# The feed-forward of a hybrid block, by halves of the tokens, with hidden units in pairs on the partitions

**Profiler page.** The page is one execution under the profiler, slowest core; times in us unless marked ns, Lnnn a source line. Parts: engine busy times, 40 slices in busy tenths (PEclk is TensorE's granted clock), DMA queues, the critical chain, the costliest instruction groups (busy, mean ns, idle before and its releaser), DMA issues. The chain is left out here.

```text
span 593.5 us, 5355 instructions; the slowest of 8 cores (583.6 to 593.5 us)
## 1 busy us (share of the span) xinstructions
PE 467.0 (79%) x1788; PEld 166.4 (28%) x1788; DVE 487.8 (82%) x478; ACT 278.9 (47%) x421; POOL 250.6 (42%) x184
## 2 busy tenths in 40 slices
PE   1945699999999999878666696778669676877787
PEld 1520022222222222343322232223213222322543
DVE  7249978988988971478789999999999999999464
ACT  1420167778778789415374433454335422332051
POOL 2550650002202000044157586766747676661070
PEclk9975589999999999889897888999989999999958
DMA  8367483032030000000069300000000000000002
GB/s 211 66 162 216 116 194 77 16 71 60 17 73 11 14 21 18 1 0 0 1 187 299 91 0 1 0 1 1 1 1 0 0 0 1 1 0 0 1 0 71
DMA packets 25563, 29.68 MB, mean 50 GB/s; under 512 B 7888, under 2 KB 21104, under 8 KB 25152
## 3 DMA queue, kind: packets, MB, share of 16 engines
q1 hardware_dynamic: 25536, 29.35, 19.0%
HBM read 21.99 MB, written 5.41 MB: 46 GB/s over the span
## 5 line engine op out<-in xcount | busy, mean ns | idle before, releaser
L1079 POOL TENSOR_TENSOR scan_in<-scan_dtx,scan_b 128x1024 f32<-128x1024 f32 x63 | 147.9, 2355 | 65.8 <-DVE scan_h L1147 58.1
L533 DVE TENSOR_REDUCE attn_maxima<-attn_p 128x1 f32<-128x1024 f32 x128 | 149.9, 1217 | 26.2 <-PE attn_p L697 24.0
L619 ACT ACTIVATE attn_probs<-attn_p 128x512 f32<-128x512 f32 x256 | 132.6, 624 | 66.0 <-PE attn_p L709 51.8
L1147 DVE TENSOR_TENSOR_SCAN scan_h<-scan_decay,scan_in 128x1024 f32<-128x1024 f32 x64 | 146.4, 2288 | 4.9 <-ACT scan_decay L1250 1.2
L1344 PE MATMUL scan_y_sum<-scan_hc,const_ident 128*128 128x512 f32 x256 | 135.9, 657 | 1.1 <-DVE y L1163 1.1
L1250 ACT ACTIVATE scan_decay<-y,const_a 128x1024 f32<-128x1024 f32 x64 | 71.6, 1118 | 137.8 <-DVE scan_h L1147 135.8
L1332 PE MATMUL scan_c_wide<-scan_c,const_pick 48*128 48x512 bf16 x128 | 25.8, 400 | 65.3 <-DVE scan_hc L1156 60.1
L1156 DVE TENSOR_TENSOR scan_hc<-scan_h,scan_c_wide 128x1024 f32<-128x1024 f32 x64 | 76.5, 1195 | 0.5 <-PE scan_c_wide L1332 0.5
L695 PE MATMUL attn_p<-attn_k,attn_q_lo 64*128 64x512 bf16 x128 | 54.9, 431 | 20.6 <-DVE attn_maxima L533 11.1
L723 PE MATMUL attn_p<-attn_probs,attn_v 128*32 128x512 f32 x512 | 69.1, 612 | 0.9 <-ACT attn_probs L619 0.8
L1344 PEld LDWEIGHTS scan_y_sum<-scan_hc,const_ident 128*128 128x128 f32 x256 | 45.5, 198 | 49.8 <-issue 48.7
(11 more groups left out here) (168 smaller groups left out, 509.6 us busy)
## 6 DMA issues: line engine op xcount, KB each, us to landing
scan_b<-b_rows SPq DMA_DIRECT2D x3, 2048.0 KB, 18.1
qk_parts<-attn_parts SPq DMA_DIRECT2D x16, 256.0 KB
attn_q_lo<-qk_parts SPq DMA_DIRECT2D x24, 128.0 KB, 3.1
attn_q_hi<-qk_parts SPq DMA_DIRECT2D x24, 128.0 KB, 3.4
attn_k<-qk_parts SPq DMA_DIRECT2D x24, 128.0 KB, 5.1
scan_b<-b_rows SPq DMA_DIRECT2D x4, 512.0 KB, 6.4
const_x<-x SPq DMA_DIRECT2D x2, 512.0 KB, 6.7
out<-const_x SPq DMA_DIRECT2D x4, 256.0 KB, 2.2
```

The lines of the kernel that those rows point to most:

```text
L533: nc.vector.tensor_reduce(maxima[i][:, c:c + 1], psM[m % 2][:, :], AX.X, ALU.max, negate=True)\
L619: nc.scalar.activation(probs[s % 2][:, h, :], psT[BANK[GH * s + h]], ACT.Exp, scale=SCALE)\
L1079: nc.gpsimd.tensor_tensor(ins[:, n % NU, :], dtx[:, d % NDX, :], bb[:, s, :], ALU.mult).then_inc(in_ready, 1)
L1147: nc.vector.tensor_tensor_scan(h[:, n % NST, :], decays[:, n % NDEC, :], ins[:, n % NU, :], 0.0, ALU.mult, ALU.add).then_inc(scanned, 1)
```

**Timings so far.**

- time, median of 3 runs: 595.5 us
- the profiled execution's own time: 595.31 us
- its span on the slowest core (core 6): 593.5 us
- spans of all cores: 583.6 to 593.5 us
- busy: TensorE, VectorE, ScalarE, GpSimd: 467.0, 487.8, 278.9, 250.6 us
- first feed-forward, from its first instruction to its last: 246.0 to 283.0 us
- second feed-forward, from its first instruction to its last add: 552.3 to 591.0 us

**Task.**

```python
M, INNER = 64, 16
def ffn(x, Win, bin_, W1, b1, W2, b2, Wout, bout):       # x: 1024 x 256 per core, float32
    s = jnp.einsum('btd,dm->btm', x, Win) + bin_          # 64 units per token
    h = jax.nn.relu(s[..., None] * W1 + b1)               # 16 hidden values per unit
    g = jnp.einsum('btmh,mh->btm', h, W2) + b2
    return jnp.einsum('btm,md->btd', g, Wout) + bout
...
x = x + attention(layernorm(x))
x = x + ffn(layernorm(x), ...)
x = x + selective_scan(layernorm(x))
x = x + ffn(layernorm(x), ...)
```

**Change tried.** The units are projected twice, onto partitions 0 to 63 and 64 to 127 (the weight matrix stands twice side by side), so a tile of 512 tokens holds hidden value j on the lower partitions and j+8 on the upper. Each half of the tokens has eight such tiles: ScalarE makes the even ones as relu(w1 s + b1), VectorE the odd ones as max(w1 s, -b1), whose missing w2 b1 is put into the bias of g. TensorE weights all of them with 128x64 matrices that also fold j and j+8 together, even tiles into PSUM rows 0 to 63, odd ones into 64 to 127; ScalarE adds the bias, and the expansion contracts over 128 rows with Wout standing twice. The halves follow each other with their own tiles and PSUM rows. The constants are loaded with 17 transfers where there were 24, and GpSimd builds eight 128x64 matrices where it built four 128x128, and the bias of g.

```diff
-DVE_SUMS, PE_WEIGHS = (1, 2, 4, 5, 7, 8, 10), (0, 3, 6, 9)
-DVE_MAKES, POOL_MAKES = (11, 12, 13), (14, 15)
-PILE = (0, 11, 3, 14, 12, 6, 13, 15, 9)
+PAIRS = INNER // 2
+ACT_PAIRS, DVE_PAIRS = (0, 2, 4, 6), (1, 3, 5, 7)
...
-        self.win = sb("win", [P, CB, M])
-        self.cols = sb("cols", [P, 2, 1])
-        self.w1, self.b1, self.w2 = (sb(n, [P, INNER]) for n in ("w1", "b1", "w2"))
-        self.w2_diag = sb("w2_diag", [P, len(PE_WEIGHS), P])
-        self.wout = [sb(f"wout{h}", [P, D]) for h in range(2)]
+        self.win = sb("win", [P, CB, P])
+        self.cols = sb("cols", [P, 2])
+        self.w1, self.b1, self.w2 = (sb(n, [P, PAIRS]) for n in ("w1", "b1", "w2"))
+        self.minus_b, self.g_terms = (sb(n, [P, PAIRS]) for n in ("minus_b", "g_terms"))
+        self.g_bias = sb("g_bias", [P, 1])
+        self.folded = sb("folded", [P, M])
+        self.w2_diag = sb("w2_diag", [P, PAIRS, M])
+        self.wout = sb("wout", [P, D])
...
-                for n, j in enumerate(PE_WEIGHS):
-                    nc.gpsimd.tensor_scalar(const.w2_diag[:, n, :], const.ident[:, :], const.w2[:, j:j + 1], 0.0,
+                cols, half = const.cols, const.ident[:, M:P]
+                nc.gpsimd.tensor_tensor(const.folded[:, :], const.ident[:, 0:M], half, ALU.add).then_inc(diag_ready, 1)
+                nc.gpsimd.tensor_scalar(const.minus_b[:, :], const.b1[:, :], -1.0, 0.0, ALU.mult, ALU.add)\
+                    .then_inc(diag_ready, 1)
+                nc.gpsimd.tensor_tensor(const.g_terms[:, :], const.w2[:, :], const.b1[:, :], ALU.mult)\
+                    .then_inc(diag_ready, 1)
+                for n, j in enumerate(DVE_PAIRS):
+                    pool.wait_ge(diag_ready, DB + 3 + n)
+                    so_far = cols[:, 1:2] if n == 0 else const.g_bias[:, :]
+                    nc.gpsimd.tensor_tensor(const.g_bias[:, :], so_far, const.g_terms[:, j:j + 1], ALU.add)\
+                        .then_inc(diag_ready, 1)
+                for j in range(PAIRS):
...
-        s = st.sb("s", [P, HALF])
-        hidden = [st.sb(f"hidden{i}", [P, HALF]) for i in range(RELUS)]
-        made = {units: [st.sb(f"{who}_unit{i}", [P, HALF]) for i in range(MADE)]
-                for who, units in (("dve", DVE_MAKES), ("pool", POOL_MAKES))}
-        g = st.sb("g", [P, HALF])
+        hidden = [st.sb(f"hidden{h}", [P, PAIRS, HALF]) for h in range(2)]
+        s = [st.sb(f"s{h}", [P, HALF]) for h in range(2)]
+        g = [st.sb(f"g{h}", [P, HALF]) for h in range(2)]
         ps = [begun_sum if i == 0 and begun else st.ps(f"p{i}", [P, PAIR]) for i in range(4)]
-        psX, psU, psOut = ps[2:4], ps[0], ps[0:2]
-        psG = psX[0][:, 0:HALF]
+        psX, psOut = ps[2:4], ps[0:2]
+        psU, psG = ([pair[:, n * HALF:(n + 1) * HALF] for pair in psX] for n in range(2))
...
-        def make_unit(engine, queue, units, n):
-            j, tile = units[n], made[units][n % MADE][:, :]
-            queue.wait_ge(s_ready, 1)
-            if n >= MADE:
-                queue.wait_ge(piled, PILE.index(units[n - MADE]) + 1)
-            engine.tensor_scalar(tile, s[:, :], const.w1[:, j:j + 1], const.b1[:, j:j + 1], ALU.mult, ALU.add)\
-                .then_inc(linear[units], 1)
-            queue.wait_ge(linear[units], n + 1)
-            engine.tensor_scalar(tile, tile, 0.0, const.w2[:, j:j + 1], ALU.max, ALU.mult).then_inc(unit_made[units], 1)
...
-            for n in range(len(POOL_MAKES)):
-                make_unit(nc.gpsimd, pool, POOL_MAKES, n)
...
-            for h in range(2):
+            def add(h):
                 for n in range(2):
                     dve.wait_ge(mixed, 2 * h + n + 1)
                     tiles = x[:, h * HT + 2 * n:h * HT + 2 * n + 2, :]
                     nc.vector.tensor_tensor(tiles, tiles, two_tiles(ps[h], n), ALU.add).then_inc(added, 1)
-                dve.wait_ge(added, 2 * (h + 1))
-                norm.statistics(nc, dve, h, x)
-            for h in range(2):
-                norm.scale(nc, dve, h, x)
+            add(0)
+            dve.wait_ge(added, 2)
+            norm.statistics(nc, dve, 0, x)
+            add(1)
+            norm.scale(nc, dve, 0, x)
+            dve.wait_ge(added, 4)
+            norm.statistics(nc, dve, 1, x)
+            norm.scale(nc, dve, 1, x)
+            def make(h):
+                dve.wait_ge(s_ready, h + 1)
+                for j in DVE_PAIRS:
+                    nc.vector.tensor_scalar(hidden[h][:, j, :], s[h][:, :], const.w1[:, j:j + 1], const.minus_b[:, j:j + 1],
+                                            ALU.mult, ALU.max).then_inc(dve_hidden, 1)
+            make(0)
             dve.wait_ge(norm.transposed, 2 * CB)
             nc.vector.tensor_copy(xnT[:, CB - 1, HALF:T], psX[1][:, (CB - 1) * HALF:CB * HALF]).then_inc(copied_last, 1)
-            def add_unit(n):
-                j = DVE_SUMS[n]
-                dve.wait_ge(relu_ready, j + 1)
-                terms, weight = hidden[j % RELUS][:, :], const.w2[:, j:j + 1]
-                if n == 0:
-                    ins = nc.vector.tensor_scalar(g[:, :], terms, weight, const.cols[:, 1, :], ALU.mult, ALU.add)
-                else:
-                    dve.wait_ge(summed, n)
-                    ins = nc.vector.scalar_tensor_tensor(g[:, :], terms, weight, g[:, :], ALU.mult, ALU.add)
-                ins.then_inc(summed, 1)
-            for n in range(len(DVE_SUMS)):
-                if n % 2 == 0 and n // 2 < len(DVE_MAKES):
-                    make_unit(nc.vector, dve, DVE_MAKES, n // 2)
-                add_unit(n)
-            dve.wait_ge(summed, len(DVE_SUMS))
-            dve.wait_ge(piled, len(PILE))
-            nc.vector.tensor_tensor(g[:, :], g[:, :], psG, ALU.add).then_inc(summed, 1)
+            make(1)
...
-            for h, c in [(h, c) for h in range(2) for c in range(CB)][:-1]:
+            def copy(h, c):
                 act.wait_ge(norm.transposed, CB * h + c + 1)
                 nc.scalar.activation(xnT[:, c, h * HALF:(h + 1) * HALF], psX[h][:, c * HALF:(c + 1) * HALF], ACT.Copy)\
                     .then_inc(copied, 1)
-            act.wait_ge(units_ready, 1)
-            nc.scalar.activation(s[:, :], psU[:, 0:HALF], ACT.Identity, bias=const.cols[:, 0, :]).then_inc(s_ready, 1)
-            act.wait_ge(s_ready, 1)
-            for j in range(len(DVE_SUMS) + len(PE_WEIGHS)):
-                if j - RELUS in DVE_SUMS:
-                    act.wait_ge(summed, DVE_SUMS.index(j - RELUS) + 1)
-                elif j - RELUS in PE_WEIGHS:
-                    act.wait_ge(piled, PILE.index(j - RELUS) + 1)
-                nc.scalar.activation(hidden[j % RELUS][:, :], s[:, :], ACT.Relu, bias=const.b1[:, j:j + 1],
-                                     scale=const.w1[:, j:j + 1]).then_inc(relu_ready, 1)
+            def make(h):
+                act.wait_ge(units_ready, h + 1)
+                nc.scalar.activation(s[h][:, :], psU[h], ACT.Identity, bias=const.cols[:, 0:1]).then_inc(s_ready, 1)
+                act.wait_ge(s_ready, h + 1)
+                for j in ACT_PAIRS:
+                    nc.scalar.activation(hidden[h][:, j, :], s[h][:, :], ACT.Relu, bias=const.b1[:, j:j + 1],
+                                         scale=const.w1[:, j:j + 1]).then_inc(act_hidden, 1)
+            for c in range(CB):
+                copy(0, c)
+            make(0)
+            copy(1, 0)
+            make(1)
+            for h in range(2):
+                act.wait_ge(piled, h + 1)
+                nc.scalar.activation(g[h][:, :], psG[h], ACT.Identity, bias=const.g_bias[:, :]).then_inc(g_ready, 1)
...
-            for h in range(2):
-                norm.transpose(nc, pe, h, const.ident, psX[h])
-            pe.wait_ge(added, 2)
-            for c in range(CB):
-                for h in range(2):
+            def project(h):
+                for c in range(CB):
                     if h * CB + c < 2 * CB - 1:
                         pe.wait_ge(copied, CB * h + c + 1)
                     else:
                         pe.wait_ge(copied_last, 1)
-                    mm = nc.tensor.matmul(psU[h * M:(h + 1) * M, 0:HALF], const.win[:, c, :],
-                                          xnT[:, c, h * HALF:(h + 1) * HALF], start=c == 0, stop=c == CB - 1)
-            mm.then_inc(units_ready, 1)
-            for n, j in enumerate(PILE):
-                if j in PE_WEIGHS:
-                    pe.wait_ge(relu_ready, j + 1)
-                    weight, terms = const.w2_diag[:, PE_WEIGHS.index(j), :], hidden[j % RELUS]
-                else:
-                    units = DVE_MAKES if j in DVE_MAKES else POOL_MAKES
-                    pe.wait_ge(unit_made[units], units.index(j) + 1)
-                    weight, terms = const.ident[:, :], made[units][units.index(j) % MADE]
-                nc.tensor.matmul(psG, weight, terms[:, :], start=n == 0, stop=n == len(PILE) - 1).then_inc(piled, 1)
-            pe.wait_ge(s_ready, 1)
-            pe.wait_ge(added, 4)
-            pe.wait_ge(summed, len(DVE_SUMS) + 1)
```

(63 more changed lines are left out.)

**Effect.** The kernel now needs 0.53% more time.

The changed kernel takes 598.39 us (median) against 595.17 us for the kernel before beside it: the ratio is 1.0053, with an interval from 1.0036 to 1.0069. It is slower by 3.2 us. The medians are of all eight executions of each kernel; the ratio leaves out the slow ones, one of the kernel before (609 us) and two of the changed kernel (623 us, the cores of one die at a mean granted clock of 0.80 to 0.84).

The account below looks back on a forecast made before the run. No engine bounds the two feed-forwards, only the length of each chain of waiting steps; 1.7 us saved in the first and 1.2 us in the second, together 2.9 us, gave 592.6 us, range 589.3 to 596.5.

Parts of the forecast that it names:

- VectorE's order: First feed-forward: VectorE scales the first half before the second half's statistics, giving 1.4 us back; second half's scaling later by about as much.
- the overlap of the column groups: Weighting: 16 matmuls instead of 9 overlap in pairs, like eight input-projection records in 2.48 us where one after another takes 4.
- The clock in the first stage: First feed-forward taken at full speed; clock 0.62 only in the second's projections, up to 2 us more each.
- VectorE slowed by GpSimd: First feed-forward: GpSimd's bias add may delay the first half's tiles from 266.7 to 268.3; stage 282, or 280.4 without it.
- The first half's weighting: First feed-forward: last copy and second projection follow the tiles, to 270.7; only a later four tiles' weighting is counted, 1.8 us.
- the hand-overs between engines: First feed-forward after the second projection: steps added end to end, such as g 0.7, expansion 1.9, add 0.7.
- the sum: First feed-forward, added step by step from the first half's units at 262.9 to the last add: 282, against 283.0.
- The prediction's own way to a slower kernel: Second stage: TensorE at half speed through first weighting and both projections, or column groups not overlapping: about 598 us; slower 0.19.

**Why the prediction was wrong.**

The prediction was 592.6 us, 2.9 us faster; the change is 3.2 us slower (598.39 against 595.17 us, ratio 1.0053). It had the first feed-forward 1.7 us and the second 1.2 us shorter; in the medians over the cores the first came out 2.9 us longer (40.1 against 37.2) and the second 0.25 us longer (35.15 against 34.9). The main cause is two costs that the change puts on the chain of the feed-forwards. The projection of the first half's units runs on a TensorE at half clock, in the first feed-forward on all eight cores and in the second on three or four of them; and in both feed-forwards the first half's tiles on VectorE are held up by GpSimd's add of the output bias. In both profiles of the changed kernel the slowest core, which sets the time, had the slow projection in both feed-forwards. On one chip the changed kernel stood at 1.0067 of the kernel before; with a few unread matmuls that keep TensorE busy ahead of that projection at 1.0011, with the bias add put behind the tiles at 1.0027, and with both at 0.9971 (590.2 us, the kernel before 592.2).

**VectorE's order, and the overlap of the column groups: right.** VectorE's scaling of the first half follows GpSimd's deviations by 0.04 us, where it came 1.46 us behind them before. Four matmuls of the weighting in alternating column groups took 1.94 us, and 3.65 us where the order made them follow each other in one group; with that order the kernel stood at 1.015 of the kernel before (602.6 against 592.8 us), without it at 1.005 and 1.007.

**The clock in the first stage: the step that failed most.** The prediction took the first feed-forward at full speed, and added slow projections in the second alone; the granted clock of 0.62 that it had for the second is that of core 6 of the kernel before, one of two cores out of eight whose second feed-forward was slow (38.7 against 34.9 us). The first stage's projection was slow too, on all eight cores of a repeated profile of the changed kernel: 3.4 to 3.75 us where it takes 1.96 us at a granted clock of 1.00 (2.4 GHz). On core 0 of the first profile TensorE stood idle ahead of it for 2.35 us, did eight small transposes in 1.46 us and stood idle for 1.13 us again; the granted clock of the four microseconds around the projection was 0.58, and 0.50 on the slowest core of the repeated profile, which is the level of 1.2 GHz. The kernel before has its low clock at about the same place (core 6, transposes and window):

```profile
259.90 3.60 PE L124 MATMUL ffn_p<-const_ident,ffn_xn 128*128 128x128 f32 x16 [3.24 <-DVE ffn_xn L116]
...
260.00:264.00 4.00, 4.00 (x19) 2.98 (x20) 2.65 (x8) 1.68 (x3) 2.50 (x3) 0.57 0.00 0
```

But there the stretch of 0.57 held mainly the transposes, which follow VectorE's scaling and ended 1.05 us behind it, and the projections of both halves came last, overlapped in two column groups, in 2.48 us together. Now each projection fills all 128 columns, and the first stands alone in front of everything else. This cost 1.2 to 2 us in each stage that it hit. With unread matmuls that kept TensorE busy ahead of it the projection took 1.96 us at a granted clock of 1.00, and the kernel's time fell by 3.0 us in the medians, 3.3 us by the ratio.

**VectorE slowed by GpSimd: named, but at half weight and in one stage.** The prediction had 1.6 us for it in the first feed-forward, took about half, and named none for the second. The four tiles of the first half took 4.1 to 4.85 us in both stages, and 1.9 us with the bias add behind them. The stage gained 1.4 us in the first and 1.5 us in the second feed-forward (35.13 to 33.61 us at full clock), and not the whole 2.9 us by which the tiles got shorter, because the weighting then runs at TensorE's pace behind ScalarE's tiles. On the kernel's time it was 2.4 us by the ratio, 2.3 in the medians.

The Trainium skill, page "SBUF — State Buffer", section "Who interferes with whom", says that VectorE's tensor_scalar can enter a mode in which it takes the port pair shared with GpSimd, and that this pair is "an exclusive lock": the one that comes second waits for the other's whole instruction. The trace agrees that each holds up the other, but not with the whole wait: on core 0 of the changed kernel tiles of 1.48 to 1.49 us ran beside adds of 1.45 us, against 0.54 and 1.27 us alone. Side by side one tile and one add began every 1.4 us; strictly in turn it would be about 1.7 us, an estimate from the 0.46 us from tile to tile and 1.23 us from add to add where each ran alone.

**The first half's weighting, and the hand-overs between engines: left out of the sum.** Without the slowing by GpSimd the prediction's sum had the first stage 2.6 us shorter. With both costs taken away it was about 0.9 us shorter than before (36.2 to 36.5 against 37.0 to 37.45 us) and the second 1.3 us (33.6 against 34.9). The sum let the second projection follow the first half's last tile and the copies. But the weighting of the first half stands ahead of that projection in TensorE's order, and the sum had no term for it. From the kernel with TensorE kept busy and the bias add behind the tiles, first stage on core 4:

```profile
256.91 1.39 DVE L115 TENSOR_SCALAR ffn_xn<-const_x,ffn_mean_var,ffn_rstd 128x256 f32<-128x256 f32 x4 [0.34 <-POOL ffn_rstd L109]
...
259.95 1.95 PE L915 MATMUL ffn_p<-ffn_xnT,const_win 128*128 128x512 f32 x4 [0.30 <-ACT ffn_xnT L867]
...
262.66 2.93 ACT L875 ACTIVATE ffn_hidden<-ffn_s,const_b,const_w 128x512 f32<-128x512 f32 x4
...
263.53 3.65 PE L926 MATMUL ffn_p<-ffn_hidden,const_w_diag 128*64 128x512 f32 x16
...
265.50 0.57 ACT L867 ACTIVATE ffn_xnT<-ffn_p 128x512 f32<-128x512 f32 x1
...
267.12 1.98 PE L915 MATMUL ffn_p<-ffn_xnT,const_win 128*128 128x512 f32 x4
...
269.14 0.69 ACT L872 ACTIVATE ffn_s<-ffn_p,const_cols 128x512 f32<-128x512 f32 x1 [3.06 <-PE ffn_p L915]
...
272.69 0.67 ACT L885 ACTIVATE ffn_g<-ffn_p,const_g_bias 128x512 f32<-128x512 f32 x1
273.50 1.96 PE L935 MATMUL ffn_p<-const_wout,ffn_g 128*128 128x256 f32 x8 [0.84 <-ACT ffn_g L885]
...
275.40 1.94 PE L926 MATMUL ffn_p<-ffn_hidden,const_w_diag 128*64 128x512 f32 x8
...
277.38 0.69 ACT L885 ACTIVATE ffn_g<-ffn_p,const_g_bias 128x512 f32<-128x512 f32 x1 [4.03 <-PE ffn_p L926]
278.21 1.97 PE L935 MATMUL ffn_p<-const_wout,ffn_g 128*128 128x256 f32 x8 [0.88 <-ACT ffn_g L885]
...
280.29 0.69 DVE L859 TENSOR_TENSOR const_x<-const_x,ffn_p 128x512 f32<-128x512 f32 x1 [0.18 <-PE ffn_p L935]
```

The copies are done at 266.07 (265.50 + 0.57), but the weighting runs on to 267.18, and the second projection begins at 267.12, 1.05 us behind the copies. That is nearly all of what is missing ahead of s: from the first half's scaling (256.91) to the end of the second projection (269.10) it is 12.2 us, where the sum had 11.1 (258.0 to 269.1). From there s to the last add takes 11.84 us (269.14 to 280.98) where the sum had 11.3, because it let each step begin where the one before it ended: from g's end to the expansion's first matmul it is 0.14 us each time, from the expansion's end to the end of the last add 0.80, of which the sum had 0.7.

The prediction's own way to a slower kernel, TensorE at half speed in the second stage through the weighting and both projections, gave about 598 us, near the measured 598.4, but by chance: only the first projection ran at half speed, in the first stage everywhere and in the second on some cores.

Left open: whether the kernel before would gain from keeping TensorE busy as well, and whether the second projection ahead of a part of the first half's weighting would gain. Neither was tried.

**What to carry to other kernels.**

Cut into halves, a stage's first matmuls come right behind its idle time, alone on the path: look up the granted clock of that stretch and price them at it, above all where a pair that overlapped in column groups becomes matmuls of full width. When work moves to VectorE, look at what GpSimd does in that very stretch; an add that nobody waits for until the end can be ordered behind the tiles. And walk through each engine's own order when you sum a chain: the first half's weighting stood for 1.05 us in front of a projection that needs none of it, and hand-overs between the engines added up to about half a microsecond here.

**What the runs showed of the hardware that was not expected.**

Matmuls whose products nobody reads made the kernel faster: three in the first feed-forward and two in the second, 128x512 each, took the ratio to the kernel before from 1.0067 to 1.0011. The granted clock stayed at 1.00 through the first projection, on core 4 of the kernel with these matmuls alone:

```profile
256.00:260.00 4.00, 3.52 (x14) 1.45 (x12) 3.66 (x12) 0.59 (x2) 1.22 (x2) 1.00 0.00 0
260.00:264.00 4.00, 3.61 (x13) 1.48 (x12) 2.47 (x11) 1.83 (x4) 1.54 (x3) 1.00 0.00 0
```

In the profiled execution of the result the granted clock of the changed kernel stood at 0.81 for long stretches: from 263 to 283 us its mean was 0.73 to 0.81 on cores 0 to 3 and 0.91 to 1.00 on the others, and from 300 to 350 us, in the early scan, 0.73 to 0.77 on all eight. In the repeat on another chip it was 0.86 to 0.93 in that stretch of the scan, and the ratios were 1.0053 and 1.0067. The Trainium skill, page "TensorE: Matmul & The Clock Gate", section "Seeing it yourself", tells of a peak-current limiter that takes a whole die to 13/16 of the clock, 0.8125. The rows' 0.81 agrees with that figure, but not always with the whole die: with the weighting in one column group after the other, cores 4 and 5 had a mean clock of 0.79 from 560 to 598 us of their spans, and cores 6 and 7 of the same die 1.00. What set it off in one execution and not in the other, the runs here do not show.
